# Graph network on one core: operands of a stage fetched in the stage before, the last head combined on VectorE, and transposes that read rows kept in SBUF

### What is the reference?

```python
# attention, 16 heads of 32 features
seq = (x @ W_seq).reshape(N, H, DH)
scores = leaky_relu(score1[:, :, None] + score2[:, None, :]) + (1 - adj) * MASK_VAL
hidden = einsum('hij,jhd->ihd', softmax(scores), seq).reshape(N, D_IN)
x = layernorm(x + elu(hidden @ W_out + b_out))
# neighbour sum
S = (adj + adj.T) / 2 + I;  dinv = rowsum(S) ** -0.5
x = layernorm(x + (adj @ (dinv[:, None] * S * dinv[None, :])) @ x)
# third layer, per step s; R is (adj + I) over its row sums; its result is added to x and normed within the layer too
Q, K = Xa @ W1, Xa @ W3
A = softmax(top_p(Q @ W2 @ K.T, 0.9))
Z = Z + (R @ Xf) @ U1[s] + (A @ Xa) @ U2[s]
# fourth layer
x = layernorm(x + adj @ (x @ weight) + bias)
```

### Which lines change?

`attention_heads` gets the buffers for `W_out`, the bias and the first two tiles of `x`, and its queue issues their loads behind those of the last head. `attention_output` no longer loads them, and its loop of loads begins with the third tile. The last head is combined on VectorE, a quarter at a time, directly behind the sums of that quarter. `sum_and_normalise` writes the normalised rows to `k.X` at once when they are kept, without a copy and without a store to memory; the buffer of a tile is loaded anew when the tile is ready. The first `logit_factors` transposes out of `k.X`; the scratch rows `x2` are gone. The second `logit_factors` and the last `sum_and_normalise` keep their loads and stores.

```diff
--- before.py
+++ after.py
@@ -508,7 +508,7 @@
                 last.then_inc(summed, 1)
 
 
-def attention_heads(nc, k, gat, s1_rows, values):
+def attention_heads(nc, k, gat, s1_rows, values, x, W_out, b_out):
 
 
 
@@ -522,6 +522,11 @@
     V = [room.take(f"hd_V{v}", [P, NT, PARTS * BOTH], BF16) for v in range(VBUFS)]
     s1b = gat.s1b
     sums = room.take("hd_sums", [P, NT, BOTH], F32)
+    k.w_out = room.take("w_out", [P, FT, D], F32)
+    k.b_out = room.take("ao_bias", [P, D], F32)
+    k.x_in = [room.take(f"ao_x{u}", [P, D], F32) for u in range(SLOTS)]
+    next_in = nc.alloc_semaphore("hd_next_in")
+    steps = nc.alloc_semaphore("hd_steps")
     s1_in = [nc.alloc_semaphore(f"hd_s1_in{v}") for v in range(2)]
     V_in = [nc.alloc_semaphore(f"hd_V_in{v}") for v in range(VBUFS)]
     compared = nc.alloc_semaphore("hd_compared")
@@ -559,6 +564,11 @@
                 sp.dma_start(s1b[h % 2][:], s1_rows[h, :].partition_broadcast(P)).then_inc(s1_in[h % 2], 16)
                 if h + VBUFS - 2 < HEADS:
                     load_values(h + VBUFS - 2)
+            sp.dma_start(k.w_out[:], in_blocks(W_out)).then_inc(next_in, 16)
+            sp.dma_start(k.b_out[:], b_out.partition_broadcast(P)).then_inc(next_in, 16)
+            for u in range(SLOTS):
+                sp.dma_start(k.x_in[u][:], tile_rows(x, u)).then_inc(next_in, 16)
+            sp.wait_ge(next_in, (2 + SLOTS) * 16)
 
         @block.vector
         def _(dve):
@@ -609,8 +619,18 @@
                 add_parts(h - 1, 2)
                 mask_rest(h, 1)
             add_parts(HEADS - 2, NQ - 1)
+            ch = Chain(dve, steps)
             for q in range(NQ):
                 add_parts(HEADS - 1, q)
+                dve.wait_ge(added, (HEADS - 1) * NQ + q + 1)
+                n = slice(q * QT, (q + 1) * QT)
+                C, up, low = k.C[:, n, HEADS - 1, :], sums[:, n, 0:DC], sums[:, n, DC:BOTH]
+                u = gat.u[:, n, HEADS - 1:HEADS].broadcast_to([P, QT, DC])
+                ul = gat.ul[:, n, HEADS - 1:HEADS].broadcast_to([P, QT, DC])
+                ch.link(nc.vector.tensor_tensor(low, C, low, ALU.subtract))
+                ch.link(nc.vector.tensor_tensor(low, low, ul, ALU.mult))
+                ch.link(nc.vector.tensor_tensor(up, up, u, ALU.mult))
+                ch.link(nc.vector.tensor_tensor(C, up, low, ALU.add))
 
         @block.tensor
         def _(pe):
@@ -660,7 +680,7 @@
         @block.gpsimd
         def _(pool):
             ch = Chain(pool, pool_steps)
-            for h in range(HEADS):
+            for h in range(HEADS - 1):
                 pool.wait_ge(added, (h + 1) * NQ)
                 C = k.C[:, :, h, :]
                 up, low = sums[:, :, 0:DC], sums[:, :, DC:BOTH]
@@ -673,13 +693,11 @@
                 pool.wait_ge(combined, h + 1)
 
 
-def attention_output(nc, k, x, W_out, b_out):
+def attention_output(nc, k, x):
 
 
     room = Room(nc, k.top)
-    w = room.take("w_out", [P, FT, D], F32)
-    bias = room.take("ao_bias", [P, D], F32)
-    xin = [room.take(f"ao_x{u}", [P, D], F32) for u in range(SLOTS)]
+    w, bias, xin = k.w_out, k.b_out, k.x_in
     hid = [room.take(f"ao_hid{u}", [P, D], F32) for u in range(SLOTS)]
     hT = [room.take(f"ao_hT{u}", [P, FT, P], F32) for u in range(SLOTS)]
     rden = [room.take(f"ao_rden{u}", [P, HEADS], F32) for u in range(SLOTS)]
@@ -687,7 +705,6 @@
     low = [room.take(f"ao_low{u}", [P, D], F32) for u in range(SLOTS)]
     stats = room.take("ao_stats", [P, 6], F32)
     mv = room.take("ao_mv", [P, 2], F32)
-    w_in = nc.alloc_semaphore("ao_w_in")
     x_in = [nc.alloc_semaphore(f"ao_x_in{u}") for u in range(SLOTS)]
     hid_ready = nc.alloc_semaphore("ao_hid_ready")
     turned = nc.alloc_semaphore("ao_turned")
@@ -704,9 +721,9 @@
 
         @block.sync
         def _(sp):
-            sp.dma_start(w[:], in_blocks(W_out)).then_inc(w_in, 16)
-            sp.dma_start(bias[:], b_out.partition_broadcast(P)).then_inc(w_in, 16)
-            with sp.Fori(0, NT // SLOTS) as g:
+            for u in range(SLOTS):
+                sp.sem_inc(x_in[u], 16)
+            with sp.Fori(1, NT // SLOTS) as g:
                 for u in range(SLOTS):
                     t = g * SLOTS + u
 
@@ -729,7 +746,6 @@
 
             pe.sem_inc(turned, SLOTS)
             pe.sem_inc(summed, SLOTS)
-            pe.wait_ge(w_in, 32)
             turn(0, 0)
             with pe.Fori(0, NT // SLOTS - 1) as g:
                 for u in range(SLOTS):
@@ -793,7 +809,6 @@
 
             dve.sem_inc(low_ready, SLOTS)
             dve.sem_inc(rows_ready, SLOTS)
-            dve.wait_ge(w_in, 32)
             def step(t, u, ahead=True):
                 if ahead:
                     divide(t + 3, 1 - u)
@@ -998,12 +1013,16 @@
                 sp.dma_start(rows[u][:], tile_rows(base, u)).then_inc(rows_in[u], 16)
             for t in range(NT):
                 u = t % RING
-                sp.wait_ge(out_ready, t + 1)
-                sp.dma_start(tile_rows(out, t), rows[u][:]).then_inc(rows_out[u], 16)
+                if not keep:
+                    sp.wait_ge(out_ready, t + 1)
+                    sp.dma_start(tile_rows(out, t), rows[u][:]).then_inc(rows_out[u], 16)
                 if t + RING < NT:
-                    sp.wait_ge(rows_out[u], 16 * (t // RING + 1))
+                    if keep:
+                        sp.wait_ge(out_ready, t + 1)
+                    else:
+                        sp.wait_ge(rows_out[u], 16 * (t // RING + 1))
                     sp.dma_start(rows[u][:], tile_rows(base, t + RING)).then_inc(rows_in[u], 16)
-            for u in range(RING):
+            for u in range(0 if keep else RING):
                 sp.wait_ge(rows_out[u], 16 * NT // RING)
 
         @block.tensor
@@ -1051,11 +1070,8 @@
                 nc.vector.bn_aggr(mv[:], stats[:]).then_inc(var_ready, 1)
                 dve.wait_ge(root_ready, t + 1)
                 ch.link(nc.vector.reciprocal(rstd[:], sd[:]))
-                normal = nc.vector.tensor_scalar(rows[u][:], rows[u][:], mv[:, 0:1], rstd[:], ALU.subtract, ALU.mult)
-                if keep:
-                    ch.link(normal)
-                    normal = copied_by_vector(nc, k.X[:, t, :], rows[u][:])
-                normal.then_inc(out_ready, 1)
+                normal = k.X[:, t, :] if keep else rows[u][:]
+                nc.vector.tensor_scalar(normal, rows[u][:], mv[:, 0:1], rstd[:], ALU.subtract, ALU.mult).then_inc(out_ready, 1)
                 dve.wait_ge(out_ready, t + 1)
 
 
@@ -1118,18 +1134,19 @@
                 cols = slice(max(a, SLOTS) * P, b * P)
                 sp.dma_start(q_rows[:, cols], q2[:, cols].bitcast(F32)).then_inc(q2_out, 16)
 
-            load(0)
+            if s:
+                load(0)
             for n, W in enumerate((W3, W1)):
                 sp.dma_start(w31[:, :, n, :], in_blocks(W)).then_inc(w_in, 16)
                 sp.dma_start(w2[DA:P, n, :], W2).then_inc(w_in, 16)
             sp.dma_start(u_out[:], in_blocks(U_out)).then_inc(u_in, 16)
             sp.dma_start(u_on[:], in_blocks(U_on)).then_inc(u_in, 16)
-            for t in range(1, RING):
+            for t in range(1, RING if s else 0):
                 load(t)
             if s == 0:
                 sp.dma_start(br[:], beta.partition_broadcast(P)).then_inc(beta_in, 16)
             for t in range(NT):
-                if t + RING < NT:
+                if s and t + RING < NT:
                     load(t + RING)
                 if t > 1 and t % 4 == 1:
                     store_queries(t - 4, t)
@@ -1148,10 +1165,11 @@
         @block.tensor
         def _(pe):
             def turn(t):
-                pe.wait_ge(xa_in[t % RING], 16 * (t // RING + 1))
+                if s:
+                    pe.wait_ge(xa_in[t % RING], 16 * (t // RING + 1))
                 if t >= SLOTS:
                     pe.wait_ge(xT_ready, t - SLOTS + 1)
-                transpose_tile(nc, psT[t % SLOTS], xa[t % RING], k.ident).then_inc(turned, 1)
+                transpose_tile(nc, psT[t % SLOTS], xa[t % RING] if s else k.X[:, t, :], k.ident).then_inc(turned, 1)
 
             turn(0)
             for t in range(NT):
@@ -2268,7 +2286,6 @@
 
     s1_rows = scratch("s1_rows", [HEADS, N])
     x1 = scratch("x1", [N, D])
-    x2 = scratch("x2", [N, D])
     x3 = scratch("x3", [N, D])
     q_rows = scratch("q_rows", [P, N])
     Xa = [scratch(f"Xa{n + 1}", [N, D]) for n in range(STEPS)]
@@ -2287,11 +2304,11 @@
     phases = [
         lambda: prepare_and_score(nc, k, adjT, gat, x, L0_gnn_W_seq, L0_gnn_a1, L0_gnn_a2, s1_rows),
         lambda: lower_slope_sums(nc, k, gat, s1_rows, values),
-        lambda: attention_heads(nc, k, gat, s1_rows, values),
-        lambda: attention_output(nc, k, x, L0_gnn_W_out, L0_gnn_b_out),
+        lambda: attention_heads(nc, k, gat, s1_rows, values, x, L0_gnn_W_out, L0_gnn_b_out),
+        lambda: attention_output(nc, k, x),
         lambda: normalised_sum(nc, k, adj, x1),
```

(4 more changed lines are left out.)

### What did one profiled run look like?

One profiled execution on the slowest core, in us unless ns is written; L12 is line 12 of the kernel. 1 busy time (PEld: TensorE's weight loads), 2 busy tenths in 40 slices (PEclk: granted clock), 3 DMA queues, 4 the chain that ended last, 5 costly groups with the idle time before them and its releaser, 6 DMA issues. The chain is left out here.

```text
span 2649.7 us, 31718 instructions
## 1 busy us (share of the span) xinstructions
PE 2360.8 (89%) x12496; PEld 1521.4 (57%) x12496; DVE 1691.8 (64%) x2379; ACT 1235.7 (47%) x1669; POOL 343.3 (13%) x249
## 2 busy tenths in 40 slices
PE   9789899999669997997999799899996999995898
PEld 4568799999337785544555355444443444442377
DVE  6830499997573334446665112799999999833845
ACT  5520699996241231212322111746898988410342
POOL 0000033333027100000000000152330000001100
PEclk9889999999889998998999899999997999997999
DMA  8140112220146113320000121111103000004512
GB/s 318 50 197 1 66 74 86 86 87 29 56 126 201 34 53 127 98 79 13 16 21 19 64 67 52 43 50 36 36 26 111 22 14 17 20 20 163 186 44 88
DMA packets 83550, 191.89 MB, mean 72 GB/s; under 512 B 11184, under 2 KB 15280, under 8 KB 79280
## 3 DMA queue, kind: packets, MB, share of 16 engines
q1 hardware_dynamic: 81088, 185.60, 20.2%
q10 hardware_dynamic: 2304, 4.20, 0.4%
HBM read 126.58 MB, written 63.18 MB: 72 GB/s over the span
## 5 line engine op out<-in xcount | busy, mean ns | idle before, releaser
L624 PE MATMUL hd_ps<-hd_V,hd_B 128*128 128x198 bf16 x4096 | 355.8, 249 | 14.1 <-DVE hd_B L568 8.5
L624 PEld LDWEIGHTS hd_ps<-hd_V,hd_B 128*128 128x128 fp8e4 x4096 | 353.8, 98 | 16.1 <-DMA hd_V<-values 5.9
L655 ACT ACTIVATE hd_B<-s1b,steep_s 128x2048 fp8e4<-128x2048 f32 x174 | 331.0, 1989 | 13.6 <-PE hd_ps L624 13.6
L1714 PE MATMUL n_banks<-X,AT 128*128 128x512 bf16 x1536 | 336.8, 379 | 0.0
L1735 PE MATMUL n_banks<-X,n_WT 128*128 128x512 f32 x512 | 255.2, 651 | 32.4 <-ACT n_WT L1832 32.4
L1714 PEld LDWEIGHTS n_banks<-X,AT 128*128 128x128 fp8e4 x1536 | 150.4, 98 | 181.6 <-issue 0.7
L1429 PE MATMUL n_banks<-X,n_WT 128*128 128x512 f32 x512 | 230.7, 599 | 7.0 <-ACT n_WT L1468 7.0
L583 DVE TENSOR_SCALAR hd_B<-s1b,minus_s 128x2048 fp8e4<-128x2048 f32 x82 | 149.1, 1881 | 137.6 <-PEq L2308 137.6
L493 PE MATMUL lo_ps<-lo_V,AT 128*128 128x264 bf16 x1536 | 182.9, 282 | 25.1 <-ACT C L485 12.9
L1735 PEld LDWEIGHTS n_banks<-X,n_WT 128*128 128x128 f32 x512 | 103.0, 209 | 151.5 <-issue 130.9
L825 PE MATMUL l_ps<-l_X,l_slots 128*128 128x512 f32 x768 | 178.9, 396 | 6.6 <-DVE l_X L818 6.6
(11 more groups left out here) (268 smaller groups left out, 3557.1 us busy)
## 6 DMA issues: line engine op xcount, KB each, us to landing
raw<-in_adjT SPq DMA_DIRECT2D x16, 1024.0 KB, 6.2
s1b<-s_rows SPq DMA_DIRECT2D x16, 1024.0 KB, 6.5
ns_raw<-in_adj SPq DMA_DIRECT2D x64, 256.0 KB, 3.0
values<-lo_V SPq DMA_DIRECT2D x16, 792.0 KB, 11.5
hd_V<-values SPq DMA_DIRECT2D x16, 792.0 KB, 4.5
l_rows<-x SPq DMA_DIRECT2D x32, 256.0 KB, 2.7
hop_parts<-n_parts SPq DMA_DIRECT2D x16, 384.0 KB, 2.6
X<-hop_parts SPq DMA_DIRECT2D x1, 6144.0 KB, 19.1
```

The costliest lines, as they stand in the source:

```text
L624: return nc.tensor.matmul(ps[q][:, i % QT // 2, (i % 2) * PARTS * BOTH:(i % 2 + 1) * PARTS * BOTH], B[h % 2][:, j, i * P:(i + 1) * P], V[h ...
L655: last = nc.scalar.activation(B[h % 2][:, j, :], s1b[h % 2][:], ACT.Sigmoid, bias=gat.steep_s2[:, j, h:h + 1], scale=STEEP, saturate=False)
L1714: last = nc.tensor.matmul(out, k.AT[:, j, node * P:(node + 1) * P], k.X3[:, j, n, :], start=False, stop=m >= NT and j == NT - 1 and n == P ...
```

### What were the times without the change?

| what | value |
|---|---|
| median of 3 runs | 2649.23 us (2648.21 to 2651.38) |
| the profiled execution | 2651.47 us, span 2649.7 us |
| mean granted clock of TensorE | 0.95 |
| TensorE busy | 2360.8 us (89%) |
| VectorE busy | 1691.8 us (64%) |
| ScalarE busy | 1235.7 us (47%) |
| GpSimd busy | 343.3 us (13%) |
| last GpSimd operation of the heads ends | 666.62 us |
| TensorE, first projection by `W_out` (8 matmuls) | 4.75 us |
| TensorE, each of the next ones | 3.60 us |
| transfer share of the 16 DMA engines, 667 to 674 us and 1032 to 1047 us | 0.71 and 0.75 |

### What was predicted before the run?

Gains were placed at two stage borders where TensorE has nothing to do and every microsecond is paid in full. 9.7 + 1 + 6.4 = 17.1 us, of which 16.5 taken, gave 2632.7 us, between 2627 and 2640.

### What happened to the run time?

The edit saved 0.66% of the run time.

| | before | after |
|---|---|---|
| median | 2648.76 us (2645.8 to 2652.28, 6 runs) | 2631.34 us (2627.62 to 2635.31, 6 runs) |
| ratio, 95% interval | | 0.9934 [0.9921, 0.9947] |
| span of the profiled execution | 2649.7 us | 2629.3 us |
| mean granted clock of TensorE | 0.95 | 0.954 |
| moved by transfers | 191.89 MB | 183.49 MB |

The kernel became 17.4 us faster, 0.66%; the interval stands for 14 to 21 us. The two profiled executions lie 20.4 us apart, more than the medians do, so the two seams, the phase borders that the change touches, are read by themselves, each from a mark in front of it.

A forecast was written before the change was run, and what follows sets the result against it.

The forecast's parts named there:

- Early fetch of weights and bias: Heads to output projection: weights already there, VectorE starts about when the old kernel issued the load; 6.2 us gone.
- Last head on VectorE: Heads to output projection: three quarters of the combination hide in VectorE's waits; 1.2 us replaces GpSimd's 4.75 us, 3.5 us gone.
- A warmer clock at the first projection by the output weights: Output projection: TensorE's pause shrinks, so its first projection, 4.75 us instead of 3.60, may keep more clock; 1 us.
- Earlier opening of the factors: Normalised rows to logit factors: without store and copy the stage opens at about 1029.4 instead of 1031.88; 2.5 us.
- First projection of the factors started by the second matrix: Logit factors: first output projection waits for the second matrix alone, starting at 1042.5 instead of 1046.44; 3.9 us.
- The counter-case: TensorE's 2361 busy us: granted clock falls one per cent as pauses are gone, costing 24 us, ending at 2656 us; slower 0.03.
- That the rest stays as it was: Inside the stages the work stays as it is; the later tiles of the factors lose no wait.
- the two clock terms: First projections behind both borders: 1 us from a warmer clock at the output projection, 3.9 us from the factors' earlier start.

The follow-up runs named there:

- the first part alone: Kernel before with only the changes of `attention_heads` and `attention_output`; store, copy and loads of normalised rows as before: 2637.63 us against 2649.5 us, ratio 0.9958.

### Why was the prediction right, and where a step missed?

The main cause: the change shortens two borders between stages, at which TensorE stood idle and nothing else was left to do. From the last tile or quarter in front of a border to the second projection behind it, the attention border went from 21.15 to 11.07 us (10.1 us less) and the border in front of the first logit factors from 30.20 to 25.15 us (5.1 us less), together 15.1 us. The kernel became 17.4 us faster, with an interval of 14 to 21 us; the 2.3 us beyond the borders lie within it and are ascribed to nothing. With the first border alone changed the kernel took 2637.6 us, with the second alone 2642.8 us, against 2649.5 us for the kernel before, run beside them; the two ratios multiply to 0.9935, and the whole change measured 0.9934.

- **Early fetch of weights and bias, predicted 6.2 us.** Right. With the fetch early and GpSimd still combining the last head, the first division came 7.2 us after the start of the last sum, against 13.1 us before: 6.0 us. In the kernel before the idle time in front of that division ended with the landing of the bias rows; after, it ends with the engines' meeting. The Trainium skill, "DMA: Bandwidth & Descriptors", section "Rules for kernel authors", advises to issue a transfer early and wait for it late, and the traces here agree with 6.0 us.
- **Last head on VectorE, predicted 3.5 us.** Right, to the tenth. Put back on GpSimd, with the early fetch kept, it cost 3.5 us. What lies behind the last sum is a fourth of the work, four operations of 0.30 us, instead of the whole on GpSimd, four of 1.09 to 1.23 us. The other three quarters sit in VectorE's waits for sums.
- **A warmer clock at the first projection by the output weights, predicted 1 us.** Too large: 4.75 us became 4.28 us, 0.5 us, at a mean granted clock of 0.86 instead of 0.77. The other traces agree: 4.66 to 4.77 us in three with the late fetch, 4.28 to 4.40 us in five with the early one. TensorE's pause in front of it was 4.8 us instead of 14.3 us, and the projection was still slower than the 3.60 us of the next ones.
- **Earlier opening of the factors, predicted 2.5 us.** The forecast let the stage behind the second border (`logit_factors`, the factors) issue its first transfer earlier, without the last store and the copy in front of it. Right: 2.5 us, 0.5 us of it the copy and its gap, and 2.0 us the landing of the last store. With the store alone put back, and nobody reading it, the next stage issued 3.0 us behind the last operation instead of 1.0. The Trainium skill, "DMA: Bandwidth & Descriptors", section "Anatomy of one DMA — SWDGE (gpsimd) path", puts the fixed cost of a transfer that GpSimd issues at about 2.0 us and most of it in the confirmation that the data has landed; it adds the bytes over 436 GB/s, which for 256 KB would make about 2.6 us by an estimate. Here such a store, issued by SyncE, took 2.0 us in all, and the measurement decides.
- **First projection of the factors started by the second matrix, predicted 3.9 us.** This stage multiplies each tile by two 512x512 matrices, and the forecast let the first of these products begin when the second matrix has landed, no longer behind the rows of the second tile. The step was mis-sized: 2.6 us. The start was foretold rightly, it is 3.7 us earlier behind the stage's first issue and is released by the second matrix. (The matrix landed 7.9 us behind its own issue, practically the 8.0 us of before; the 0.6 us that the forecast took off for 256 KB less came as 0.4 us of earlier issue.) What the step left out is that the length of the projection depends on the clock that it finds: 5.37 us after, at a mean granted clock of 0.68, and 4.21 us before, at 0.85. Before, transposes and the key and query products ran directly in front of it, at half clock, 2.6 us long; after, that work is done early and the engine stands 4.9 us. That the clock sets the length is shown: with 24 spare transposes in that wait the granted clock was 1.00 and the projection took 3.70 us. That the new order alone lowers the clock is not shown. With the old order the projection took 4.21 and 4.25 us in two traces, but with only the first border changed it took 5.26 us, also at 0.68, though the same 2.6 us of work ran in front of it; with the new order it took 5.37 to 6.39 us in four traces. From the stage's first issue to the second projection it was 24.0, 24.1 and 25.1 us with the old order and 21.4, 21.6, 21.6 and 22.5 us with the new one, in the mean 2.6 us less. The Trainium skill, "TensorE: Matmul & The Clock Gate", section "What's actually happening", gives two levels, 1.2 and 2.4 GHz, set by how busy the array has been; the half clock in these pauses and the full one after the spare transposes agree with it.
- **The counter-case, a clock one per cent lower, 24 us.** It did not come: the mean granted clock was 0.95 before and 0.954 after in the profiled executions, and 0.952 to 0.954 in the six runs of the kernel after.
- **That the rest stays as it was.** Borne out. The later projections of the factors take 3.60 us as before. That the neighbour sums between the borders took 97.6 us in the trace of before and 95.5 us in that of after is not shown to be an effect of the change: a second trace of the kernel before gave 93.7 us, one with the second border alone changed 95.5 us, and five with the early fetch 92.9 to 95.5 us. The means of the two groups, 95.6 and 94.2 us, differ by 1.4 us, less than the traces within either group, so a part of the 2.3 us may lie there. From the last projection by the output matrix of the second factors to the end, which is the same code in every kernel, it was 996.3 us before and 993.9 us after, and 992.4 to 999.1 us in eight traces. The lighter traffic is not the main cause: with the first border alone changed the transfers were the old 191.89 MB and the kernel was 11.9 us faster.

The errors of the two clock terms, 0.5 and 1.3 us, make up 1.8 of the 2.0 us that the sum of 17.1 us had above the 15.1 us that the borders gave. The forecast took 16.5 us of the 17.1 and named no row for the difference. Against these 16.5 us the borders gave 1.4 us less, and the medians gave 2.3 us more than the borders. The two lie in opposite directions, so it is in part luck that the forecast of 2632.7 us lies 1.4 us from the median of 2631.3 us.

### What carries over to other kernels?

At a border where all engines meet, list what the next stage waits for first and what the last stage waits for last, and price each by its own row: here a fetch (6.0 us), a long operation on a slow engine that splits into pieces (3.5 us), and the landing of a store that nobody in the next stage needs (2.0 us) stood one behind the other, so each came off nearly in full. When a change lets work start earlier out of a wait, price that work at the clock that it will find: here a projection started 3.7 us earlier and took 1.2 us longer, as its granted clock was 0.68 and not 0.85. A stage's length in one trace of each kernel is no evidence of a change of 2 us: here a second trace of the old kernel was 1.8 us shorter in the neighbour sums than that of the changed one, and the 5.26 us above warn of the same for a single projection.

One wait is left at the second border: the first projection behind it reads only the first of the two 512x512 matrices, which in the kernel after landed at about 1023.8 us (issued at 1017.85, 5.9 us to landing), while the code waits for both, until 1026.4 us. No run here waits for the first alone.

### What did the runs show of the hardware?

- The first projection after the wait took 4.21 and 4.25 us in two traces of the kernel before, and 5.26 us in a third kernel with the same order of work around it (the first part alone); with transposes out of the kept rows it took 5.37, 5.59, 5.63 and 6.39 us. Against 3.60 us at the full clock the price of a pause of some 5 us was 1.8 to 2.8 us, and it varied by 1 us with nothing changed at that place, in the old order as in the new one.
- With TensorE busy during the load, the second matrix landed 1.6 us later than in the kernel after (9.5 us behind its issue, against 7.8 to 8.1 in seven traces). One trace shows it, and whether the transposes caused it stays open.
- The neighbour sums, the same instructions every time, took 92.9 to 97.6 us in eight traces.
